# Attention written out without loops, and local values in 64x64 quarters in two passes

### What does this kernel compute?

```python
h = x * rsqrt(mean(x * x) + 1e-6) * norm_w
q, k, v = proj(w_q), proj(w_k), proj(w_v)          # 16 heads of 64
ll = einsum('bhnqd,bhnkd->bhnqk', qw, kw) * scale  # windows of W = 128 rows
ll = where(tril(ones((W, W), bool)), ll, NEG)      # causal inside a window
...                                                # idx: the 32 rows with the highest scores
lg = where(idx <= pos, einsum('bhsd,bhgd->bhsg', q, kg) * scale, NEG)
attn = softmax(concatenate([ll, lg], -1), -1)
o = einsum('bhnqk,bhnkd->bhnqd', a_loc, vw)        # local values
o = o + einsum('bhsg,bhgd->bhsd', attn[..., W:], vg)
return x + einsum('bse,ed->bsd', o, w_out)
```

### Which lines change?

The loops over the batches of all five engines are written out. The local values of a step are computed in quarters of TensorE (64 keys by 64 columns), in two passes: the first, in the place of the old one, takes in each half of the keys one pair of heads, the second, after the second scores, the other pair. Where keys are the late half of a window, only the late 64 queries are multiplied.

```diff
--- before.py
+++ after.py
@@ -1150,6 +1150,7 @@
             exp_done, rec_ready, prob_ready = (sem(n) for n in ("exp_done", "rec_ready", "prob_ready"))
             turn_done, turn_evac, pv_done, o_evac = (sem(n) for n in ("turn_done", "turn_evac", "pv_done", "o_evac"))
             out_done, out_read, mask_set = sem("out_done"), sem("out_read"), sem("mask_set")
+            pv_crossed = sem("pv_crossed")
             gd_ready, gathered, gw_ready = sem("gd_ready"), sem("gathered"), sem("gw_ready")
             vg_done, vg_saved, e2_ready, wc = sem("vg_done"), sem("vg_saved"), sem("e2_ready"), sem("wc")
             g_added, sf_ready, inv_ready, silu_ready = sem("g_added"), sem("sf_ready"), sem("inv_ready"), sem("silu_ready")
@@ -1178,7 +1179,7 @@
                         sp.dma_start(piece_of(x_fin[:], k), x_rows[k][b]).then_inc(xf_loaded, DMA)
 
                 load(0)
-                with sp.Fori(0, B - 1) as b:
+                for b in range(B - 1):
                     finish(b)
                     sp.wait_ge(out_stored, b * (PIECES * DMA) + PIECES * DMA)
                     load(b + 1)
@@ -1247,21 +1248,37 @@
                                 if blk == 1:
                                     t.then_inc(s_done[w % 2], 1)
 
-                def values_local(b, g):
+                def values_local(b, g, crossed):
 
                     i, par = b * G + g, g % 2
-                    pe.wait_ge(a_evac, B * G * USES if isinstance(i, int) and i == B * G - 1 else (i + 2) * USES)
-                    if g == 0:
-                        wait(pe, out_read, b * 1)
-                    wait(pe, o_evac, i * 2)
-                    for w in range(W):
-                        pe.wait_ge(turn_evac, i * TURNS + w + 1)
-                        for p in range(2):
-                            for c in (2 * p, 2 * p + 1):
-                                r0 = HD * (c % 2)
-                                pe.matmul(ob[p][r0:r0 + HD, w * P:(w + 1) * P],
-                                          vv[par][:, w, HOME[c] * HD:(HOME[c] + 1) * HD],
-                                          pT[:, w, c, :], start=(w == 0), stop=False, skip_group_check=True)
+                    if crossed:
+                        pe.wait_ge(a_evac, B * G * USES if isinstance(i, int) and i == B * G - 1 else (i + 2) * USES)
+                        if g == 0:
+                            wait(pe, out_read, b * 1)
+                        wait(pe, o_evac, i * 2)
+                    else:
+
+                        pe.wait_ge(pv_crossed, (i + 1) * 2)
+                    for v in range(W // 2):
+                        if crossed:
+                            pe.wait_ge(turn_evac, i * TURNS + 2 * v + 2)
+                        settle(pe)
+
+                        for half_rows in range(2):
+                            for k in range(2):
+                                w = 2 * v + (k if not half_rows else 1 - k)
+                                keys, p = slice(k * HP, (k + 1) * HP), (1 - k if crossed else k)
+                                m0 = w * P + (HP if half_rows and w % 2 == 0 else 0)
+                                m1 = w * P + (HP if half_rows and w % 2 == 1 else P)
+                                for c in (2 * p, 2 * p + 1):
+                                    r0 = HD * (c % 2)
+                                    t = pe.matmul(ob[p][r0:r0 + HD, m0:m1],
+                                                  vv[par][keys, w, HOME[c] * HD:(HOME[c] + 1) * HD],
+                                                  pT[keys, w, c, m0 - w * P:m1 - w * P],
+                                                  start=(crossed and v == 0 and not half_rows), stop=False,
+                                                  skip_group_check=True)
+                                if crossed and v == W // 2 - 1 and half_rows:
+                                    t.then_inc(pv_crossed, 1)
 
                 def values_global(b, g):
 
@@ -1332,9 +1349,10 @@
                     scores(b, g, 0)
                     if before_it:
                         turn(*before_it, (3, 4), True)
-                        values_local(*before_it)
+                        values_local(*before_it, True)
                     scores(b, g, 1)
                     if before_it:
+                        values_local(*before_it, False)
                         values_global(*before_it)
                     if after_it:
                         project(*after_it, (0, 1, 2, 3))
@@ -1366,13 +1384,14 @@
                 for g in range(G):
                     step(0, g, first=True)
                 pe.wait_ge(wout_loaded, HG * DMA)
-                with pe.Fori(1, B - 1) as b:
+                for b in range(1, B - 1):
                     for g in range(G):
                         step(b, g)
                 for g in range(G):
                     step(B - 1, g, last=True)
                 turn(B - 1, G - 1, (3, 4), False)
-                values_local(B - 1, G - 1)
+                for crossed in (True, False):
+                    values_local(B - 1, G - 1, crossed)
                 values_global(B - 1, G - 1)
                 last_output((G - 1,))
 
@@ -1516,7 +1535,7 @@
                 weights()
                 for g in range(G):
                     step(0, g, first=True)
-                with dve.Fori(1, B - 1) as b:
+                for b in range(1, B - 1):
                     for g in range(G):
                         step(b, g)
                 for g in range(G):
@@ -1586,7 +1605,7 @@
                         .then_inc(vg_saved, 1)
                 for g in range(G):
                     step(0, g, first=True)
-                with act.Fori(1, B - 1) as b:
+                for b in range(1, B - 1):
                     for g in range(G):
                         step(b, g)
                 for g in range(G):
@@ -1663,7 +1682,7 @@
                 global_values(0, 0)
                 for g in range(G):
                     step(0, g)
-                with pool.Fori(1, B - 1) as b:
+                for b in range(1, B - 1):
                     for g in range(G):
                         step(b, g)
                 for g in range(G):
```

### What did one profiled run look like?

One profiled execution on the slowest core, in us unless ns is written; L12 is line 12 of the kernel. 1 busy time (PEld: TensorE's weight loads), 2 busy tenths in 40 slices (PEclk: granted clock), 3 DMA queues, 4 the chain that ended last, 5 costly groups with the idle time before them and its releaser, 6 DMA issues.

```text
span 766.7 us, 21675 instructions
## 1 busy us (share of the span) xinstructions
PE 724.6 (95%) x7106; PEld 619.5 (81%) x7106; DVE 518.7 (68%) x2109; ACT 441.2 (58%) x1467; POOL 437.3 (57%) x581
## 2 busy tenths in 40 slices
PE   3999999998999998899999999999999999999996
PEld 2888888887999987678877887887887887888875
DVE  5986777653444442777598597598598598598684
ACT  3233333323334324588597587588588588588683
POOL 4585555546223330387577577577577586587572
PEclk9999999998999999999999999999999999999999
DMA  8930000003043311000001001001001001001001
GB/s 187 292 113 29 21 25 25 28 28 107 15 139 105 122 32 49 2 22 9 12 13 38 10 11 36 10 11 36 10 11 36 10 14 33 10 18 29 12 20 42
DMA packets 44589, 33.93 MB, mean 44 GB/s; under 512 B 4704, under 2 KB 39520, under 8 KB 44512
## 3 DMA queue, kind: packets, MB, share of 16 engines
q1 hardware_dynamic: 39552, 23.48, 11.0%
q0 software_dynamic: 4096, 8.40, 3.8%
q10 hardware_dynamic: 864, 1.18, 0.6%
HBM read 20.98 MB, written 12.06 MB: 43 GB/s over the span
## 4 chain that ended last, share of the span: by engine, by line
PE 43%; DVE 7%; issue 5%; POOL 3%; ACT 1%; DVEq 0%; POOLq 0%; ACTq 0%
PE bank L1294 7%; PE bank L1305 7%; PE bank L1262 6%; PE bank L180 5%; PE bank L182 4%; PE bank L181 4%; PE bank L1244 4%; PE bank L1238 3%; PE bank L1272 3%; DVE sm L1394 2%; POOL prob L1623 1%; ACT ex L1539 1%; DVE kT L1414 1%; DVE qT L1412 1%; DVE late L1431 1%
## 5 line engine op out<-in xcount | busy, mean ns | idle before, releaser
L1539 ACT ACTIVATE ex<-sm,nmx 128x160 f32<-128x160 f32 x512 | 211.5, 420 | 11.7 <-DVE nmx L1394 11.6
L1623 POOL TENSOR_TENSOR prob<-ex,rec 128x512 f32<-128x512 f32 x128 | 133.3, 1041 | 125.9 <-DVE rec L1403 122.8
L1394 DVE CUSTOM_DVE_ANT_0 sm<-bank,maskb 128x160 f32<-128x160 f32 x512 | 133.2, 321 | 39.7 <-PE bank L1244 27.5
L1557 ACT ACTIVATE pT<-bank 128x512 f32<-128x512 f32 x128 | 73.0, 591 | 97.1 <-PE bank L1294 97.1
L632 ACT ACTIVATE sil<-bank 128x512 f32<-128x512 f32 x64 | 38.3, 598 | 109.6 <-PE bank L182 107.2
L1539 ACT ACTIVATION_READ_ACCUMULATOR ex<-sm,nmx 128x1 f32 x512 | 99.0, 193 | 0.0
L348 POOL DMA_INDIRECT xg_dram<-xn_all,dest_all x64 | 65.1, 1017 | 29.9 <-issue 16.8
L1294 PE MATMUL bank<-ident,prob 128*128 128x128 f32 x512 | 74.9, 277 | 2.3 <-POOL probg L1623 2.0
L1632 POOL DMA_INDIRECT g_st<-eo_dram,gd x64 | 62.6, 978 | 21.0 <-issue 12.7
L672 PEld LDWEIGHTS bank<-wsd,acts 128*128 128x128 f32 x512 | 66.3, 191 | 10.2 <-DVE acts L527 5.6
L527 DVE TENSOR_TENSOR acts<-sil,bank 128x512 f32<-128x512 f32 x64 | 43.5, 686 | 41.2 <-PE bank L182 34.0
(11 more groups left out here) (229 smaller groups left out, 1788.6 us busy)
## 6 DMA issues: line engine op xcount, KB each, us to landing
xg_dram<-zeros SPq DMA_DIRECT2D x1, 2560.0 KB, 10.8
xgr<-xg_dram SPq DMA_DIRECT2D x8, 320.0 KB, 3.5
eo_dram<-late SPq DMA_DIRECT2D x8, 320.0 KB, 2.8
wge<-in_L_ffn_rg SPq DMA_DIRECT2D x8, 256.0 KB, 3.8
wue<-in_L_ffn_ru SPq DMA_DIRECT2D x8, 256.0 KB, 4.5
wde<-in_L_ffn_rd SPq DMA_DIRECT2D x8, 256.0 KB, 2.9
xn_all<-in_L_attn_x SPq DMA_DIRECT2D x8, 128.0 KB, 4.0
xg_dram<-xn_all,dest_all POOLq DMA_INDIRECT x64
```

The costliest lines, as they stand in the source:

```text
L1394: t = dve.tensor_tensor_reduce(out=sm[w % 2][:, c0 + c, :], in0=o[:, c * KEYS:(c + 1) * KEYS], in1=maskb[:, w, :], scale=-1.0, scalar=BIG, ...
L1539: t = act.activation(ex[w % 2][:, c, :], sm[w % 2][:, c, :], ACT.Exp, bias=nmx[w % 2][:, c:c + 1], scale=-1.0, accum_out=ssum[w % 2][:, c: ...
L1557: act.activation(dst, o[:], ACT.Copy).then_inc(turn_evac, 1)
L1623: t = pool.tensor_tensor(dst[:, w, :, :], ex[w % 2][:, :, k0:k1], rec[w % 2][:].unsqueeze(2).to_broadcast([P, HG, k1 - k0]), ALU.mult)
```

### How long did it take before?

| | |
|---|---|
| time, median of 3 | 768.41 us |
| profiled execution, its time | 768.58 us |
| its span | 766.7 us |
| instructions | 21675 |
| granted clock, mean | 0.989 of full |
| TensorE busy | 724.6 us (95%) |
| VectorE busy | 518.7 us (68%) |
| ScalarE busy | 441.2 us (58%) |
| GpSimd busy | 437.3 us (57%) |
| local values, L1262 | 1024 matmul instructions, 63.2 us busy |

### Faster or slower?

About level: a run takes 0.44% less time than it did.

The kernel with the change takes 765.57 us (median of 6 runs, 765.24 to 765.75) against 769.09 us (median of 6, 768.17 to 769.45) for the kernel before: a ratio of 0.9956, 95% interval 0.9943 to 0.9969. It is 3.5 us faster; 771.5 us was forecast, 3.1 us slower than the first three runs of the kernel before.

The account below looks back on a forecast made before the run. TensorE was taken to bound the stage. Ordinary steps lose 6.2 us, the loop's edges give back 2.7 and the last step 0.4: +3.1 us, so 771.5 us, 8 times in 10 within 763 to 778.

Parts of the forecast that it names:

- across and behind the jumps: At the loop's edges between batches: writing the loops out gives back 0.4 us, seven times, 2.7 us in all.
- the last step: The attention's last step, which has no scores to compute: it gains 0.4 us.
- all other steps: 24 ordinary attention steps, each losing 0.26 us to the split local values: 6.2 us slower.
- what the loop costs: Local values' start to second scores at an edge: 2.28 us falls to 1.39, plus 0.77 second pass, perhaps 0.25 TensorE's jump.
- TensorE's own pause at the jump: TensorE's own jump at the loop's edge: writing the loop out perhaps gains 0.25 us.
- The ordinary step: Attention step away from the edges: second scores start 0.51 us earlier, then a 0.77 us second pass; it loses 0.26 us.
- The wait for the masks: Before the second scores: first pass ends at about 563.22, TensorE waits until 563.84 for VectorE to have read both score banks.
- What the quarters themselves bring: Local values in each step: a quarter less streaming, 1.55 us for both passes against 1.90, alone 0.35 us a step, 11 us.

### Why was the prediction wrong?

The prediction said: TensorE sets the pace; the split local values make an ordinary step longer, because TensorE then waits for VectorE's masks; the loops written out give a little back; in sum 3.1 us slower. Measured was 3.5 us faster (ratio 0.9956, 0.9943 to 0.9969).

**The main cause is VectorE's loop.** With that loop alone written out, and nothing else changed, the kernel took 762.46 us against 768.71; with all five loops written out it took 761.15 us, 7.6 us less. The new local values then cost about 4 us of these, and 3.5 us of gain are left.

| term | forecast | measured, from the distances between steps in the two traces |
|---|---|---|
| across and behind the jumps | -2.7 us, 7 of them | -6.4 us, 5 of them |
| the last step | -0.4 us | +1.1 us |
| all other steps | +6.2 us | +2.3 us |
| sum | +3.1 us | -3.0 us (the two spans) |

**The step that failed: what the loop costs.** The prediction took 0.63 us for an edge of the loop, 0.38 of lateness and 0.25 of TensorE's own pause, of which the split takes 0.26 again: 0.4 us for each of seven edges. Only five are jumps back, and with the old local values each costs 1.4 us, 7.0 us in all. The price was read from one edge and from one stretch of it, the start of the local values to the second scores. Three things were missed. That edge was nearly the mildest: at the five jumps TensorE waited 0.28 to 0.79 us for VectorE's masks, 2.6 us in all. VectorE was late already before the jump, so that GpSimd divided 0.34 us later and TensorE stood another 0.31 us for it; this comes not from the jump but from a mask copy of VectorE whose address holds the loop's counter (0.43 us, against 0.23 with the loop written out), and TensorE stood as long where the loop is left. And the step behind the jump took 19.61 us, against 19.24 with the loops written out, of which 0.17 us is a wait of TensorE for VectorE's sum and the rest was not followed. The distance from one batch's last step to the next one's first was in the trace of before, 12.93 to 13.42 us, beside 12.36 where the loop is left without a jump back.

**TensorE's own pause at the jump**, taken as 0.25 us of gain, was worth nothing: with TensorE's loop alone written out the kernel took 768.81 us against 768.68, since TensorE then waited for VectorE.

**The ordinary step: right mechanism, too large a size.** This term was off by as much as the loop's, 3.9 us; with either of the two right and the rest as forecast the sum would have been about 0.7 us faster. The wait for the masks came as forecast, 0.34 us in nearly every step (31 waits, 11.8 us in all). One such step became 0.09 us longer, forecast were 0.26. The second scores began 1.32 us behind the local values' start where 1.39 was forecast, and they took 0.89 us to the next quarter instruction where they had taken 1.03 to the global values; the second pass took 0.81 us for 0.77. With both passes put ahead of the second scores the wait was gone and the kernel took 761.83 us, so the second pass's place is what cost about 3.5 us.

**The last step: wrong side.** A gain of 0.4 us was forecast for want of scores there, and it lost 1.09 us. The timeline of the kernel after, where L1275 is the local values, first pass and then second:

```profile
750.72 0.56 PE L1275 MATMUL bank<-pT,vv 64*64 64x128 f32 x16
...
751.73 0.58 ACT L1576 ACTIVATE pT<-bank 128x512 f32<-128x512 f32 x1
...
752.45 0.56 PE L1275 MATMUL bank<-pT,vv 64*64 64x128 f32 x16 [1.17 <-ACT pT L1576]
753.21 0.90 PE L1275 MATMUL bank<-pT,vv 64*64 64x128 f32 x32 [0.20 <-PE bank L1275]
```

The first pass reaches window 3 after half of its work, before ScalarE has copied it, and waits 1.17 us; the old local values came to that window after three quarters of their work, 0.3 us of waiting at most, and its last step took 12.39 us, against 13.48.

**What the quarters themselves bring is almost nothing.** A quarter less streaming was to give 0.35 us a step. With everything else alike (loops out, all local values ahead of the second scores) two passes of quarters took 1.86 us and the old halves 1.90. The second pass waits 0.19 us for the first, and it waits for the end of it: the first pass counts with its full length, 0.98 us, the second with the 0.69 us up to the start of the scores, where 0.77 each was forecast.

**The two parts of the change aren't a sum.** With all loops kept, the quarters took 808.65 us, 40 us more than the kernel before; with TensorE's loop alone written out and the quarters 774.7. The longer body made each of TensorE's five jumps cost about 7 us more: two stands, 3.56 to 4.02 and 2.06 to 2.45 us, and a lower clock behind them (0.51 of full). So writing TensorE's loop out, worth nothing for the old body, is what makes the new one bearable.

That this is the fetching of code is an inference, from the queues that carry instructions. The first two lines are of the kernel before, the third of the kernel before with VectorE's loop alone written out (packets, MB, share):

```profile
q8 instruction: 30, 0.49, 0.3%
q14 instruction: 47, 0.39, 0.2%
...
q14 instruction: 31, 0.25, 0.1%
```

Queue q8 brought 30 packets in the kernel before and with VectorE's loop written out, and 55 with TensorE's, so it carries TensorE's code. In the loop of the kernel before it brought none over four jumps (418 to 643 us). With the quarters in loops it brought 78 in all, more than the 64 of the written-out kernel, and 36 over four jumps (421 to 678 us). At each of the five jumps it brought one while TensorE stood for the first time and one in the 0.5 us ahead of its second stand, and TensorE went on 2.3 to 3.4 us behind each.

VectorE's idle time at its jump shows the same sign. Queue q14 brought fewer packets with its loop written out, 31 for 47, though the program is longer; and at each of the five jumps of the kernel before one packet of q14 came within 0.4 us of the start of the idle time, which ended 2.1 to 2.5 us behind it. Where the loop is left there was neither. That the engines wait for just these packets isn't shown.

The Trainium skill, "Runtime: NRT & Kernel Launch", section "Instruction fetch mechanics", says that fetching runs straight ahead, and that a jump to code outside the two blocks then held must wait for a DMA; it gives TensorE room for 2048 instructions and most others for 512. The trace agrees in kind: stands of 4.00 and 2.37 us behind TensorE's jump with the longer body, and packets with them. It doesn't agree with two blocks for TensorE: five further copies of the shorter body brought 25 packets more, five a copy, and yet its loop jumped without a packet of q8. Nor does a body longer than the room explain the longer one: it has 768 matmuls and as many weight loads, 1536 in all, against 640 of each, and would be about six packets by the same count (an estimate). Why that body was fetched again in every iteration stays open.

### What carries over to other kernels?

Price a loop by the distance between the same event in neighbouring steps, over every jump, on the engine that sets the pace: 12.93 to 13.42 us against 12.10 to 12.24 with all loops written out here, where one wait beside the jump showed 0.31. Then find whose jump it is, for the engine that others wait for may not be the busiest: VectorE, 68% busy, held up TensorE, 95% busy. And before work is moved behind a wait, see whether it was what hid the wait: the local values ahead of the second scores covered VectorE's masks, and moving half of them cost about 3.5 us, where the quarters had saved next to nothing. Last, look for addresses that hold the loop's counter: one copy of VectorE was 0.2 us longer for it, and that delay reached TensorE in every iteration.

### What did the runs show of the hardware?

- A jump back of VectorE's loop left it idle 2.02 to 2.51 us. TensorE's, with about 640 matmuls in a batch, added 0.22 us; with the 128 more that the quarters bring it stood 3.56 to 4.02 and 2.06 to 2.45 us at each jump.
- A copy of 128x128 values by VectorE took 0.43 us with the loop's counter in its address and 0.23 us without.
- After TensorE had stood 4.00 us its granted clock read 0.59 and then 0.51 over the next 7.4 us, the lower level of 1.2 GHz, and 1.00 again behind them, though it was busy for the last 4.5 us of these.
- The same second scores took 0.89 us up to a second pass of quarters and 1.02 to 1.03 us up to the global values.
